# First-layer cross attention: values in two 64-column tiles, denominators from tiles of ones, context kept on chip

### What does this kernel compute?

```python
kv_r = _apply_rope(kv_c, sin_k[None], cos_k[None])
...
scores = jnp.einsum('bhsr,bhlr->bhsl', q_r, k_r)
attn = jax.nn.softmax(scores, axis=-1)
ctx_c = jnp.einsum('bhsl,bld->bhsd', attn, kv_r)
ctx_lat = jnp.einsum('bhsd,hkd->bhsk', ctx_c, w_kc_kv)
ctx = ctx_lat.transpose(0, 2, 1, 3).reshape(Bv, Sv, H * K)
return ctx @ Wo.T
```

### What does the change do?

The two halves of the query columns become even heads and odd heads. The values have 64 columns only; the sum of the even heads goes to partitions 0 to 63 of one PSUM bank and that of the odd heads to partitions 64 to 127. After every second block, four matmuls with a stationary tile of 32 columns of ones write the column sums of two blocks and two halves to the four quarters of another bank; for that `b_pt` has three buffers. ScalarE copies both banks out, one float32 matmul with `b_sel` (1/32 where a quarter belongs to the half, else 0) spreads the denominators over 64 partitions each, ScalarE copies them out, and VectorE takes the reciprocal and multiplies. The result is the transposed context, in `q_ctx`, which lies over the second half of `q_all` (heads 8 to 15), where the queries have been read; the projection uses it there. The store to DRAM, the loads and the transposes before the projection are gone.

```diff
@@ -171,22 +171,25 @@
     cursor[0] = after_q
 
     b_q = sb("b_q", [128, 2, NQ], F32R)
-    b_of = sb("b_of", [DC + 1, 2, CHUNK])
     b_klo = sb("b_klo", [128, 2, KC * KP], F32R)
-    b_pt = sb("b_pt", [KP, 2, NQ])
-    b_ctx = sb("b_ctx", [TILE, 2, H // 2, DC])
+    b_pt = sb("b_pt", [KP, 3, NQ])
+    b_cs = sb("b_cs", [128, CHUNK])
+    b_sel = sb("b_sel", [128, 128])
+    b_ones = sb("b_ones", [KP, 32])
     b_kv = sb("b_kv", [KP, 2, KC, DC])
     b_rope = sb("b_rope", [KP, 2, KC, DC])
     b_tmp = sb("b_tmp", [KP, KC, DC])
-    b_kvr = sb("b_kvr", [KP, 2, KC, DC + 1])
+    b_kvr = sb("b_kvr", [KP, 2, KC, DC])
     cursor[0] = feat_base
     b_khi = sb("b_khi", [128, 2, KC * KP], F32R)
     b_mx3 = sb("b_mx3", [TILE, 2, H // 2, 3])
     b_mx = sb("b_mx", [TILE, 2, H // 2])
-    b_rs = sb("b_rs", [TILE, 2, H // 2])
+    b_rs = sb("b_rs", [128, CHUNK])
+    cursor[0] = xn_base
+    b_ds = sb("b_ds", [128, CHUNK])
+    cursor[0] = phase_base + 4 * (H // 2) * T
+    q_ctx = sb("q_ctx", [128, H // 2, T])
     cursor[0] = after_q
-    c_ctx = sb("c_ctx", [TILE, 2, H * DC])
-    c_ctxT = sb("c_ctxT", [128, 2, H // 2, TILE])
 
 
...
@@ -404,12 +404,6 @@
         def load_kv(b, j):
             sp.dma_start(b_kv[:, j, :, :], a["ctx"][b].rearrange("(p c) d -> p c d", c=KC)).then_inc(b_ld[j].sem, 16)
 
-        def store_ctx(b, j):
-            sp.wait_ge(b_cev.sem, b_cev.at(2 * (b + 1)))
-            for e in range(2):
-                sp.dma_start(ctx_dram.rearrange("(b s) (i e) d -> b e s i d", s=S, e=2)[b, e],
-                             b_ctx[S * e:S * e + S, j, :, :]).then_inc(b_cst[j].sem, 16)
-
         load_kv(0, 0)
         load_kv(1, 1)
         with sp.Fori(0, NSEQ // 2 - 1) as i:
@@ -417,17 +411,8 @@
                 b = 2 * i + j
                 sp.wait_ge(b_kvr_rdy.sem, b_kvr_rdy.at(b + 1))
                 load_kv(b + 2, j)
-                store_ctx(b, j)
-        for j in range(2):
-            store_ctx(NSEQ - 2 + j, j)
-        sp.wait_ge(b_cst[0].sem, b_cst[0].at(16 * NSEQ))
-        sp.wait_ge(b_cst[1].sem, b_cst[1].at(16 * NSEQ))
         sp.wait_ge(b_pv.sem, b_pv.at(NSEQ * KC))
-        with sp.Fori(0, NT // 2) as i:
-            for j in range(2):
-                sp.wait_ge(c_tr.sem, c_tr.at(2 * i + j - 1))
-                sp.dma_start(c_ctx[:, j, :], ctx_dram.rearrange("(t p) h d -> t p (h d)", p=TILE)[2 * i + j]
-                             ).then_inc(c_in[j].sem, 16)
+        sp.wait_ge(b_nrm.sem, b_nrm.at(NSEQ))
         if stages < 3:
             store_result()
             return
...
@@ -680,30 +665,24 @@
             dve.wait_ge(b_mxd.sem, b_mxd.at(24 * (b + 1)))
             v.tensor_reduce(b_mx[:, j, :], b_mx3[:, j, :, :], AX.X, ALU.max).then_inc(b_mxc.sem, 1)
 
-        def outputs(b, j):
-
-            dve.wait_ge(b_otr.sem, b_otr.at(b + 1))
-            for g in range(2):
-                o = ps[0:TILE, g, 0:4 * (DC + 1)].rearrange("p (i d) -> p i d", i=4)
-                v.reciprocal(b_rs[:, j, 4 * g:4 * g + 4], o[:, :, DC]).then_inc(ch.sem, ch.one())
+        def outputs(b):
+
+            dve.wait_ge(b_dev.sem, b_dev.at(b + 1))
+            v.reciprocal(b_rs[:], b_rs[:]).then_inc(ch.sem, ch.one())
             dve.wait_ge(ch.sem, ch.all())
-            dve.wait_ge(b_cst[j].sem, b_cst[j].at(16 * (b - j)))
-            for g in range(2):
-                o = ps[0:TILE, g, 0:4 * (DC + 1)].rearrange("p (i d) -> p i d", i=4)
-                v.tensor_tensor(b_ctx[:, j, 4 * g:4 * g + 4, :], o[:, :, 0:DC],
-                                b_rs[:, j, 4 * g:4 * g + 4].unsqueeze(2).broadcast_to([TILE, 4, DC]), ALU.mult
-                                ).then_inc(b_cev.sem, 1)
+            v.tensor_tensor(q_ctx[:, :, bass.ds(S * b, S)], b_cs[:].rearrange("p (i s) -> p i s", s=S),
+                            b_rs[:].rearrange("p (i s) -> p i s", s=S), ALU.mult).then_inc(b_nrm.sem, 1)
 
         maxima(0, 0)
         dve.wait_ge(xn_rdy.sem, xn_rdy.at(2 * NT))
         maxima(1, 1)
...
@@ -998,26 +977,36 @@
                                      ACT.Copy, scale=-1.0).then_inc(b_row.sem, 1)
 
         def exps(b, c):
-            if c >= 2 or not (isinstance(b, int) and b == 0):
-                act.wait_ge(b_pv.sem, b_pv.at(KC * b + c - 2))
+            if c >= 3 or not (isinstance(b, int) and b == 0):
+                act.wait_ge(b_pv.sem, b_pv.at(KC * b + c - 2 + c % 2))
             for g in range(2):
                 act.wait_ge(b_st.sem, b_st.at(2 * KC * b + 2 * c + g + 1))
-                nc.scalar.activation(b_pt[:, c % 2, CHUNK * g:CHUNK * g + CHUNK], ps[0:KP, 3 + (2 * c + g) % 3, 0:CHUNK],
+                nc.scalar.activation(b_pt[:, c % 3, CHUNK * g:CHUNK * g + CHUNK], ps[0:KP, 3 + (2 * c + g) % 3, 0:CHUNK],
                                      ACT.Exp).then_inc(b_exp.sem, 1)
 
         def sums_out(b):
 
             act.wait_ge(b_pv.sem, b_pv.at(KC * (b + 1)))
             if not (isinstance(b, int) and b == 0):
-                act.wait_ge(b_otr.sem, b_otr.at(b))
-            for g in range(2):
-                copy(b_of[:, g, :], ps[0:DC + 1, 6 + g, 0:CHUNK]).then_inc(b_oev.sem, 1)
+                act.wait_ge(b_den.sem, b_den.at(b))
+                act.wait_ge(b_nrm.sem, b_nrm.at(b))
+            for dst, bank in ((b_cs, 6), (b_ds, 7)):
+                copy(dst[:], ps[:, bank, 0:CHUNK]).then_inc(b_oev.sem, 1)
+
+        def denominators_out(b):
+
+            act.wait_ge(b_den.sem, b_den.at(b + 1))
+            if not (isinstance(b, int) and b == 0):
+                act.wait_ge(b_nrm.sem, b_nrm.at(b))
+            copy(b_rs[:], ps[:, 0, 0:CHUNK]).then_inc(b_dev.sem, 1)
 
         def sequence(b, nb, nj):
             for c in range(KC):
                 exps(b, c)
                 if c == 0 and not (isinstance(b, int) and b == 0):
                     sums_out(b - 1)
+                if c == 4 and not (isinstance(b, int) and b == 0):
+                    denominators_out(b - 1)
                 if nb is not None and c == 10:
                     rows_out(nb, nj)
                 if nb is not None and c == 1:
...
@@ -1038,13 +1027,7 @@
                 sequence(2 * i + j + 1, 2 * i + j + 2, j)
         sequence(NSEQ - 1, None, None)
         sums_out(NSEQ - 1)
-        with act.Fori(0, NT // 2) as i:
-            for j in range(2):
-                t = 2 * i + j
-                act.wait_ge(c_tr.sem, c_tr.at(t + 1))
-                act.wait_ge(tail_rdy.sem, tail_rdy.at(NT + t - 1))
-                copy(c_ctxT[:, j, :, :].rearrange("p (q e) n -> p q (e n)", q=2), ps[:, 2 * j:2 * j + 2, 0:CHUNK]
-                     ).then_inc(c_tev.sem, 1)
+        denominators_out(NSEQ - 1)
         norm(2)
         if stages < 3:
             return
@@ -1240,12 +1223,19 @@
             if not (isinstance(nb, int) and nb == 0):
                 pool.wait_ge(b_pv.sem, b_pv.at(KC * (nb - 1)))
             p.tensor_tensor(b_kvr[:, nj, :, 0:DC], kv, b_tmp[:], ALU.add).then_inc(b_kvr_rdy.sem, 1)
-            p.tensor_copy(b_q[0:DC, nj, :].rearrange("p (h s) -> p h s", s=S), q_all[0:DC, :, bass.ds(S * nb, S)]
+            p.tensor_copy(b_q[0:DC, nj, :].rearrange("p (g i s) -> p g i s", g=2, s=S),
+                          q_all[0:DC, :, bass.ds(S * nb, S)].rearrange("p (i g) s -> p g i s", g=2)
                           ).then_inc(b_q_rdy.sem, 1)
 
         pool.wait_ge(a_qev.sem, a_qev.at(H * NCH))
         pool.wait_ge(w_ld[1].sem, w_ld[1].at(32))
-        p.memset(b_kvr[:, :, :, DC:DC + 1], 1.0).then_inc(b_one.sem, 1)
+        p.memset(b_ones[:], 1.0).then_inc(ch.sem, ch.one())
+        for g in range(2):
+            for e in range(2):
+                pool.wait_ge(ch.sem, ch.all())
+                p.memset(b_sel[64 * g:64 * g + 64, 64 * e:64 * e + 64], float(g == e) / 32).then_inc(ch.sem, ch.one())
+        pool.wait_ge(ch.sem, ch.all())
+        pool.sem_inc(b_one.sem, 1)
         prepare(0, 0)
         with pool.Fori(0, NSEQ // 2 - 1) as i:
             ch.enter(i, 6)
...
@@ -1261,6 +1251,7 @@
 
         pool.wait_ge(b_pv.sem, b_pv.at(NSEQ * KC))
         p.memset(n_qz[:], 0.0).then_inc(n_zero.sem, 1)
+        pool.wait_ge(tail_used.sem, tail_used.at(2 * NT))
         p.memset(n_v[:], 0.0).then_inc(n_zero.sem, 1)
         pool.wait_ge(w_ld[3].sem, w_ld[3].at(12 * 16))
         pool.sem_inc(n_zero.sem, 1)
@@ -1482,23 +1473,19 @@
             for r in banks:
                 if i == 0:
                     pe.wait_ge(b_klev.sem, b_klev.at(3 * nb + r + 1))
-                elif i == 2 and r < 2 and outputs_before:
-                    pe.wait_ge(b_cev.sem, b_cev.at(2 * (nb - 2) + r + 1))
+                elif i == 2 and r == 0 and outputs_before:
+                    pe.wait_ge(b_dev.sem, b_dev.at(nb - 1))
                 else:
                     pe.wait_ge(b_mxd.sem, b_mxd.at(24 * nb + 3 * (i - 1) + r + 1))
                 mm(ps[0:TILE, r, 0:4 * KP], b_q[0:MROW, nj, TILE * i:TILE * i + TILE],
```

(81 more changed lines are left out.)

### What did one profiled run look like?

The page is one execution under the profiler, slowest core; times in us unless marked ns, Lnnn a source line. Parts: engine busy times, 40 slices in busy tenths (PEclk is TensorE's granted clock), DMA queues, the critical chain, the costliest instruction groups (busy, mean ns, idle before and its releaser), DMA issues. The chain is left out here.

```text
span 3063.6 us, 51304 instructions
## 1 busy us (share of the span) xinstructions
PE 2756.9 (90%) x16360; PEld 1873.5 (61%) x16360; DVE 1666.7 (54%) x2678; ACT 1245.8 (41%) x2402; POOL 982.3 (32%) x782
## 2 busy tenths in 40 slices
PE   3358999899999999999999989989988849999997
PEld 1124666455555555656555566467766548888887
DVE  4997666544444444444444412256645556666665
ACT  3112111344444444444444422134434426666654
POOL 0452455411111111111111000034435526565664
PEclk8667999799999999999999999999979959999999
DMA  2351100000000000000000022000000015555554
GB/s 67 99 144 35 29 25 18 26 9 18 18 19 18 16 16 16 16 16 16 16 16 16 11 78 86 0 3 0 0 1 0 0 40 161 153 166 153 168 158 136
DMA packets 120261, 151.80 MB, mean 50 GB/s; under 512 B 44613, under 2 KB 93109, under 8 KB 120214
## 3 DMA queue, kind: packets, MB, share of 16 engines
q1 hardware_dynamic: 120214, 151.17, 17.2%
HBM read 141.48 MB, written 9.65 MB: 49 GB/s over the span
## 5 line engine op out<-in xcount | busy, mean ns | idle before, releaser
L1528 PE MATMUL ps<-b_pt,b_kvr 125*65 125x448 f32 x1536 | 646.0, 539 | 0.0
L1005 ACT ACTIVATE b_pt<-ps 125x448 f32<-125x448 f32 x768 | 372.0, 542 | 524.2 <-PE ps L1520 523.4
L678 DVE TENSOR_REDUCE b_mx<-ps 112x1 f32<-112x500 f32 x768 | 472.2, 670 | 201.8 <-PE ps L1489 201.8
L1528 PEld LDWEIGHTS ps<-b_pt,b_kvr 125*65 125x65 f32 x1536 | 204.5, 136 | 208.5 <-issue 162.6
L1518 PE MATMUL ps<-q_all,b_khi 128*125 (+1 forms) x768 | 326.1, 425 | 6.1 <-ACT b_pt L1005 5.6
L1489 PE MATMUL ps<-b_khi,b_q 96*112 96x500 f32 x768 | 304.3, 499 | 1.2 <-DVE b_klo L670 1.2
L1520 PE MATMUL ps<-b_q,b_klo 128*125 128x448 f32 x768 | 280.4, 365 | 0.0
L670 DVE TENSOR_TENSOR b_klo<-ps,b_khi 64x500 fp32r<-64x500 f32 x96 | 64.4, 671 | 388.5 <-ACT b_khi L893 388.5
L1321 POOL TENSOR_TENSOR e_gulo<-e_wgu,e_guhi 128x512 fp32r<-128x512 f32 x136 | 192.9, 1419 | 171.7 <-ACT e_guhi L893 169.8
L1489 PEld LDWEIGHTS ps<-b_khi,b_q 96*112 96x112 f32 x768 | 137.1, 178 | 122.2 <-issue 77.6
L1806 PE MATMUL ps<-e_xhi,e_guhi 128*128 (+1 forms) x544 | 201.5, 370 | 10.4 <-issue 10.4
(11 more groups left out here) (239 smaller groups left out, 5028.1 us busy)
## 6 DMA issues: line engine op xcount, KB each, us to landing
e_wgu<-in_W_exp SPq DMA_DIRECT2D x136, 256.0 KB, 2.7
e_tw<-route_rows SPq DMA_DIRECT2D x136, 224.0 KB, 3.3
e_wd<-in_W_exp SPq DMA_DIRECT2D x136, 128.0 KB, 2.4
b_kv<-in_ctx SPq DMA_DIRECT2D x32, 375.0 KB
m_bb<-bc_rows SPq DMA_DIRECT2D x16, 672.0 KB, 6.6
m_cc<-bc_rows SPq DMA_DIRECT2D x16, 672.0 KB, 4.7
ctx_rows<-b_ctx SPq DMA_DIRECT2D x64, 112.0 KB
c_ctx<-ctx_rows SPq DMA_DIRECT2D x16, 448.0 KB, 3.6
```

What stands on the lines that cost most here:

```text
L678: v.tensor_reduce(b_mx3[:, j, c, u:u + 1], ps[0:TILE, u, 0:4 * KP], AX.X, ALU.max).then_inc(b_mxd.sem, 1)
L1005: nc.scalar.activation(b_pt[:, c % 2, CHUNK * g:CHUNK * g + CHUNK], ps[0:KP, 3 + (2 * c + g) % 3, 0:CHUNK], ACT.Exp).then_inc(b_exp.sem, 1)
L1528: ins = mm(ps[0:DC + 1, 6 + g, 0:CHUNK], b_kvr[:, j, c, :], b_pt[:, c % 2, CHUNK * g:CHUNK * g + CHUNK], start=c == 0, stop=c == KC - 1, s ...
```

### How fast was the old version?

| | before |
|---|---|
| time, median of 3 executions | 3067.53 us (3065.68 to 3076.61) |
| the profiled execution's own time | 3065.7 us |
| its span, first to last instruction | 3063.6 us |
| PE busy | 2756.9 us (90%) |
| PE weight loads busy | 1873.5 us (61%) |
| DVE busy | 1666.7 us (54%) |
| ACT busy | 1245.8 us (41%) |
| POOL busy | 982.3 us (32%) |
| mean granted TensorE clock | 0.936 of full speed |
| stretch of 650 to 1780 us (inside the loop over sequences) | PE busy 1125.09 of 1130.00 us, DVE 532.40, ACT 516.12, granted clock 1.00 |

### Did it help?

Change in run time: +2.9%.

The changed kernel takes 3157.68 us (3152.23 to 3161.01, 4 executions) where the kernel before takes 3066.61 us: a ratio of 1.0287, 95% interval 1.0272 to 1.0303, 91 us slower.

What follows compares the result with a forecast made beforehand. TensorE was taken to bound the loop over 32 sequences. A net 1.9 us per sequence (61 us) and 21 us after the loop summed to 82 us less, giving 2985 us, range 2915 to 3055; faster 0.78.

Steps and rivals of the forecast that it cites:

- the 61 us that the loop was to give: Loop over 32 sequences: a net 1.9 us less per sequence, times 32, 61 us.
- the reciprocal and product on VectorE stay off the path: VectorE's reciprocal and product for the context: claimed to stay off the path, with no time put down.
- 0.07 us for each of 30 changes per sequence: TensorE in the loop: changes of tile shape, at an estimated 0.07 us each, take back 2.1 us per sequence.
- the side-by-side tiles: Values in the loop: a block falls from 1.50 to 0.75 us; with ones tiles added, 4.5 us less per sequence.
- The 0.5 us put down for the denominators' matmul and the copy-out: Per sequence: one 0.75 us matmul replacing eight short transposes, plus the copy-out of both sums, estimated at 0.5 us more.
- The strongest way to slower: Tiles in the loop: second passes hold up the queue, two blocks take 10 slots, about 3270 us; slower overall 0.15.
- 21 us were expected from the trip to memory and the transposes: After the loop: the 8.9 us idle wait and the transposes of 16 tiles vanish, 9 + 12 = 21 us less.

### Why was the prediction wrong?

The prediction was 2985 us, faster; the kernel takes 3157.68 us, 91 us slower than before. Of the 173 us between the two, 106 hang on the place of one reciprocal; most of the other 67 are the 61 us that the loop was to give and did not.

**The main cause: a slow reciprocal in front of the maxima.** The prediction left VectorE's part out of the sum ("the reciprocal and product on VectorE stay off the path"). Before, two reciprocals of 112 x 4 took 0.17 us each. The changed kernel takes the reciprocal of the denominators after they have been spread, 128 x 448: 2.94 us, and it stands in VectorE's order between the maxima for which TensorE's next matmuls wait. TensorE loses 1.2 us of waiting, 0.7 us at the pace of the reductions and 1.6 us since the granted clock, 1.00 before the gap, falls to 0.50 behind it; the one sequence in which it stayed at 1.00 took 39.47 us instead of 41.06. With nothing but this reciprocal and its product moved behind the last maximum, the kernel took 3051.99 us: 105.7 us less, which is 3.5 us in each of the 30 sequences in which the wait shows (105 us). So this cause alone is larger than the 91 us of the outcome. The Trainium skill, "VectorE: DVE Perf Modes", "First, the fixed hardware budget", says that the reciprocal is an iterative divide with a repeat count of 8. The trace fits that, with 2.94 us against 0.63 us for a product of the same 128 x 448; the repeat itself no run shows. The step that failed is the term put at nothing without a reason: the prediction gave neither a length for a reciprocal of this size nor what stands behind it in VectorE's order, and an engine that is busy for 54% of the time can still hold up another at that place.

**The second miss: what a change of tile shape costs.** The prediction set 0.07 us for each of 30 changes per sequence, 2.1 us, from a feed-forward group of 64 columns that started 0.10 us late. That row shows the way into the shape only; behind the 64-column groups the engine was idle. When the kernel before got 64 columns instead of 65, both halves on one tile, where nothing can overlap and the shape changes twice in most blocks, a sequence took 40.92 us instead of 37.29: 0.15 us a change on average, twice the estimate. At that price 30 changes cost 4.5 us, as much as the side-by-side tiles gain by the sum (4.5 us). With the reciprocal out of the way the changed kernel's sequence took 37.56 us, 0.27 us more than before: the 61 us expected of the loop are not there. The 0.5 us put down for the denominators' matmul and the copy-out was of the right size: the matmul takes 0.85 us, where the eight transposes took 0.45. The Trainium skill, "TensorEngine Tiling (Array Packing)", Key Properties, says that changing the mode drains TensorE. The 0.15 us is in line with that; the draining itself no run shows.

**Right: the tiles run side by side.** Four passes of 448 columns on two 64-column tiles take 0.90 us, on one tile 1.65; the kernel with both halves of the values on their own tiles, without the separate ones tiles and with the first value column left out, took 2962.59 us, that with both on one tile 3181.22, beside 3071.81 of the kernel before (one execution each). The strongest way to slower that the prediction named, a tile's second pass holding up the queue, did not happen: eight passes of ones on four tiles take 0.89 us from start to the next group's start.

**Right: what is saved behind the loop.** 21 us were expected from the trip to memory and the transposes; from the last values to the feed-forward it is 71.9 us instead of 94.7, 22.8 us less. With the reciprocal moved this is about all that the change brings: a ratio of 0.9936.

**Open.** Putting the values of two blocks together, for 18 changes instead of 30, made the kernel with the moved reciprocal 62 us slower, with waits that the one with the moved reciprocal alone does not show: in 1130 us of the loop the key transposes waited 31.4 us for GpSimd and the row scores 14.8 us for VectorE. Whether fewer changes can be had without that was not tried.

### What carries over to other kernels?

Before an engine with free time is given a new instruction, look at its length at the new size and at which waiting engine's work stands behind it in program order; here moving one 2.94 us instruction by some microseconds was worth 3.4% of the kernel. A gap on TensorE costs more than itself when the granted clock falls behind it: 1.9 us of gap and pacing took 1.6 us more in 29 of 30 sequences. Tiles side by side pay by the length of the stream between two changes of shape: with 0.15 us a change, two blocks of values gain 1.50 us and pay 0.60 for four changes, but the ones on a third shape, 0.75 us and a fifth change, use up the 0.90 us that are left.

### What did the runs show of the hardware?

- A change of TensorE's tile shape costs 0.15 us on average between streams of 448 columns (counted as 24 changes, 3.63 us per sequence), and 0.16 to 0.17 us between values and key or row scores alone (two changes, 3.33 us instead of 3.00); the way in shows as 0.09 to 0.10 us, and the way out behind a single column adds nothing that can be seen.
- Tiles of 125 rows that share their rows and differ in columns run at full rate side by side: 1.65 us became 0.90.
- A VectorE reciprocal of 128 x 448 float32 takes 2.94 us, 4.7 times a product of the same size (0.63).
- After 1.15 us of idle time and three row scores at the pace of the reductions the granted clock went from 1.00 to 0.50 (1278 to 1280 us) and was 0.84 over the next 2 us; after 1.12 us of idle time and the same pace in another sequence it stayed at 1.00.
